# Mamba-style convolution block: the product of x and D computed by ScalarE out of PSUM, with a new order of the queues

**Profile.** The page is one execution under the profiler, slowest core; times in us unless marked ns, Lnnn a source line. Parts: engine busy times, 40 slices in busy tenths (PEclk is TensorE's granted clock), DMA queues, the critical chain, the costliest instruction groups (busy, mean ns, idle before and its releaser), DMA issues.

```text
span 4464.3 us, 107346 instructions
## 1 busy us (share of the span) xinstructions
PE 4133.3 (93%) x40782; PEld 3523.2 (79%) x40782; DVE 3974.8 (89%) x7184; ACT 3057.8 (68%) x4483; POOL 3876.8 (87%) x2758
## 2 busy tenths in 40 slices
PE   0289999999999999999999999999999999999997
PEld 0268888888888888888888888888888888888886
DVE  8789999999999999999999999999999999999992
ACT  0067777777777777777776777777777777777774
POOL 0179999999999999999999999999999999999986
PEclk9889999999999999999999999999999999999998
DMA  9301111111111111111111111111111111111101
GB/s 389 124 17 39 40 32 39 40 36 37 40 38 35 39 40 31 39 40 40 34 40 39 33 39 40 32 39 40 40 34 40 39 33 39 40 32 40 41 25 33
DMA packets 114762, 212.76 MB, mean 48 GB/s; under 512 B 19664, under 2 KB 86096, under 8 KB 111184
## 3 DMA queue, kind: packets, MB, share of 16 engines
q1 hardware_dynamic: 114256, 205.90, 15.2%
HBM read 155.50 MB, written 50.33 MB: 46 GB/s over the span
## 4 chain that ended last, share of the span: by engine, by line
PE 89%; DVE 7%; issue 2%; DMA 1%; POOL 1%; ACT 0%; SPq 0%; DVEq 0%; POOLq 0%; ACTq 0%
PE conv L1108 21%; PE shared L1152 18%; PE shared L1108 18%; PE ybank L1247 9%; PE shared L1204 5%; PE ybank L1228 5%; PE shared L1194 4%; PE shared L1125 3%; PE shared L1260 2%; PE shared L1214 2%; DVE yboth L777 2%; DVE acc L829 2%; DVE acc L833 1%; PE shared L1181 1%; PE shared L1185 1%
## 5 line engine op out<-in xcount | busy, mean ns | idle before, releaser
L401 POOL TENSOR_TENSOR R<-dAs,cst 128x1024 fp32r<-128x1024 f32 x384 | 788.0, 2052 | 242.3 <-PE shared L1204 201.8
L829 DVE SCALAR_TENSOR_TENSOR acc<-conv,wcv,acc 128x504 f32<-128x504 f32 x1152 | 807.1, 728 | 79.1 <-PE conv L1108 73.7
L833 DVE SCALAR_TENSOR_TENSOR acc<-conv,wcv,acc 128x504 f32<-128x504 f32 x1152 | 801.6, 732 | 4.6
L480 POOL TENSOR_TENSOR yboth<-ya,yboth 128x512 f32<-128x512 f32 x384 | 492.9, 1284 | 69.6 <-ACT ya L556 63.4
L487 POOL TENSOR_TENSOR ylo<-yboth,yhi 128x768 fp32r<-128x768 f32 x256 | 471.9, 1855 | 61.9 <-ACT yhi L565 61.9
L424 POOL TENSOR_TENSOR L<-L,G 128x512 f32<-128x512 f32 x384 | 495.9, 1298 | 15.5 <-ACT L L655 8.7
L1108 PE MATMUL conv<-xhi,win_lo 128*128 128x512 f32 (+1 forms) x1344 | 409.4, 413 | 44.6 <-DVE xlo L979 24.0
L556 ACT ACTIVATE ya<-shared,bet,gam 128x512 f32<-128x512 f32 x384 | 298.0, 776 | 176.4 <-POOL yboth L480 120.0
L1247 PEld LDWEIGHTS ybank<-Xboth,L 64*64 64x64 f32 x12288 | 374.0, 135 | 42.0 <-issue 34.2
L1247 PE MATMUL ybank<-Xboth,L 64*64 64x64 f32 x12288 | 400.4, 220 | 0.0
L565 ACT ACTIVATE yhi<-yboth 128x768 fp32r<-128x768 f32 x256 | 209.7, 843 | 275.3 <-PE shared L1152 216.6
(11 more groups left out here) (133 smaller groups left out, 10734.7 us busy)
## 6 DMA issues: line engine op xcount, KB each, us to landing
xt<-in_x_channels_dram SPq DMA_DIRECT2D x64, 768.0 KB, 4.7
xres<-in_x_dram SPq DMA_DIRECT2D x512, 96.0 KB, 2.5
out_dram<-xres SPq DMA_DIRECT2D x512, 96.0 KB, 2.2
yboth<-in_x_channels_dram SPq DMA_DIRECT2D x8, 2048.0 KB, 9.8
acc<-in_x_channels_dram SPq DMA_DIRECT2D x8, 2048.0 KB, 9.7
Xboth<-in_x_channels_dram SPq DMA_DIRECT2D x8, 2048.0 KB, 9.8
yboth<-in_L_conv_W_in_dram SPq DMA_DIRECT2D x2, 790.0 KB, 9.2
Xboth<-in_W_out_dram SPq DMA_DIRECT2D x1, 1152.0 KB, 9.1
```

The costliest lines, as they stand in the source:

```text
L401: pool.tensor_tensor(R[:, :, :, :].rearrange("p s h l -> p (s h) l"), a, tri.unsqueeze(1).to_broadcast([128, 16, W]), ALU.mult).then_inc(s ...
L480: pool.tensor_tensor(yz[:, m], ya[:, :], yz[:, m], ALU.mult).then_inc(sem["yp"], 1)
L829: return dve.scalar_tensor_tensor(out=a[:, :, 1:W], in0=s3[:, :, 0:W - 1], scalar=weight(ky, 0), in1=a[:, :, 1:W], op0=ALU.mult, op1=ALU.add)
L833: return dve.scalar_tensor_tensor(out=a[:, :, 0:W - 1], in0=s3[:, :, 1:W], scalar=weight(ky, 2), in1=a[:, :, 0:W - 1], op0=ALU.mult, op1=A ...
```

**Starting point.**

| | before |
|---|---|
| measured, median of 3 | 4467.96 us |
| profiled execution, its time | 4466.11 us |
| its span in the trace | 4464.3 us |
| TensorE matmul busy | 4133.3 us (93%) |
| VectorE busy | 3974.8 us (89%) |
| GpSimd busy | 3876.8 us (87%) |
| ScalarE busy | 3057.8 us (68%) |
| chain that ended last | PE 89%, DVE 7%, issue 2% |

**Computes.**

```python
u = groupnorm(x, 32 groups)                    # over H, W and the channels of a group
z, xBC, dt = split(u @ W_in)                   # 384 -> 768 | 800 | 12
dt = softplus(dt + dt_bias)
xBC = silu(depthwise_conv3x3(xBC) + b_conv)    # 800 channels
xin, Bs, Cs = split(xBC)                       # 768 (12 heads of 64) | 16 | 16
# state space scan in chunks of 64 tokens (one image row), per head, A = -exp(A_log)
y_diag = sum_s (C_l . B_s) * exp(segsum(A dt))[l, s] * (xin * dt)_s
y_off  = exp(cumsum(A dt)) * (C . state)       # state carried from row to row
y = y_diag + y_off + xin * D_param             # D_param: one number per head
y = layernorm(y) * gamma + beta
out = x + (y * silu(z)) @ W_out                # 768 -> 384
```

**Modification.**

`take_x` now writes the copy of x to `Xd`, and `x_dt` multiplies it there by dt in place. `x_D` on GpSimd is gone. The new `times_D` on ScalarE reads the same PSUM bank a second time and writes x times D to `Xtok`, with one activation for each of the 12 heads of a row. The bank of x tokens is given back after `times_D`. The semaphore `xr` counts the copies, `xk` the products with D, and `xD` is gone. The operations in the queues of SyncE, GpSimd, ScalarE, VectorE and TensorE stand in a new order, with a new FILLS; none of the other operations is changed, added or removed. The new orders of GpSimd, SyncE and VectorE are left out here.

```diff
@@ -106,22 +106,22 @@
     cet_mm=3, yo_mm=3, y_mm=6, st_mm=3,
     sz=6, ya=6, xh=1, dtv=1, du=3, de=1, bc_act=2, xc_act=6, xk=6, L=6, cet=3, sbd=3, yh=4, bg=7,
     xl=1, tap=42, tapb=14, dch=15, gb=3, yv=6, bst=12, ss=3, agg=4, yn=4, ot=4,
-    xn=2, R=6, Mv=6, be=3, ce=3, xd=3, xD=3, sd=3, rs=4, yp=6, ylo=4,
+    xn=2, R=6, Mv=6, be=3, ce=3, xd=3, xr=6, sd=3, rs=4, yp=6, ylo=4,
 )
 
 
 
 FILLS = [
-    ("yT", 5, 2, "ya", 6), ("xk", 2, 1, "xk", 3), ("st", 0, 1, "ss", 1), ("df", 2, 1, "L", 3),
-    ("xk", 3, 1, "xk", 4), ("out", 0, 2, "ot", 1), ("out", 1, 2, "ot", 2), ("z", 0, 1, "sz", 1),
-    ("z", 1, 1, "sz", 2), ("df", 3, 1, "L", 4), ("z", 2, 1, "sz", 3), ("xk", 4, 1, "xk", 5),
-    ("z", 3, 1, "sz", 4), ("z", 4, 1, "sz", 5), ("z", 5, 1, "sz", 6), ("xk", 5, 1, "xk", 6),
-    ("df", 4, 1, "L", 5), ("cet", 2, 1, "cet", 3), ("df", 5, 1, "L", 6), ("out", 2, 2, "ot", 3),
-    ("st", 1, 1, "ss", 2), ("dtT", 0, -1, "dch", 1), ("df", 0, 0, "L", 1), ("se", 0, 0, "de", 1),
-    ("bcg", 0, 0, "gb", 3), ("out", 3, 2, "ot", 4), ("df", 1, 0, "L", 2), ("yT", 0, 1, "ya", 1),
-    ("yT", 1, 1, "ya", 2), ("cet", 0, 0, "cet", 1), ("yT", 2, 1, "ya", 3), ("st", 2, 1, "ss", 3),
-    ("yT", 3, 1, "ya", 4), ("xk", 0, 0, "xk", 1), ("xk", 1, 0, "xk", 2), ("yT", 4, 1, "ya", 5),
-    ("cet", 1, 0, "cet", 2),
+    ("cet", 0, 1, "cet", 1), ("yT", 2, 2, "ya", 3), ("st", 2, 2, "ss", 3), ("yT", 3, 2, "ya", 4),
+    ("yT", 4, 2, "ya", 5), ("yT", 5, 2, "ya", 6), ("cet", 1, 1, "cet", 2), ("st", 0, 1, "ss", 1),
+    ("xk", 2, 1, "xk", 3), ("df", 2, 1, "L", 3), ("xk", 3, 1, "xk", 4), ("out", 0, 2, "ot", 1),
+    ("out", 1, 2, "ot", 2), ("z", 0, 1, "sz", 1), ("df", 3, 1, "L", 4), ("z", 1, 1, "sz", 2),
+    ("z", 2, 1, "sz", 3), ("z", 3, 1, "sz", 4), ("z", 4, 1, "sz", 5), ("z", 5, 1, "sz", 6),
+    ("xk", 4, 1, "xk", 5), ("df", 4, 1, "L", 5), ("st", 1, 1, "ss", 2), ("df", 5, 1, "L", 6),
+    ("xk", 5, 1, "xk", 6), ("dtT", 0, -1, "dch", 1), ("cet", 2, 1, "cet", 3), ("out", 2, 2, "ot", 3),
+    ("se", 0, 0, "de", 1), ("df", 0, 0, "L", 1), ("xk", 0, 0, "xk", 1), ("df", 1, 0, "L", 2),
+    ("bcg", 0, 0, "gb", 3), ("out", 3, 2, "ot", 4), ("xk", 1, 0, "xk", 2), ("yT", 0, 1, "ya", 1),
+    ("yT", 1, 1, "ya", 2),
 ]
 TENANT = [(name, n, t - lag, reader, k) for t in range(-3, H + 3) for name, n, lag, reader, k in FILLS
...
@@ -429,20 +429,10 @@
                     return
                 slot = (r.parity + g) % 2
                 wait(pool, "dch", r, 12)
-                wait(pool, "xk", r, 2 * g + 2)
-                wait(pool, "st_mm", r, g - 1)
-                wait(pool, "y_mm", r, 2 * g - 2)
+                wait(pool, "xr", r, 2 * g + 2)
                 w = dt[:, r.parity, :, 4 * g:4 * g + 4].unsqueeze(3).to_broadcast([128, PR, 4, HD])
-                pool.tensor_tensor(Xd[:, slot].rearrange("p a (h d) -> p a h d", h=4),
-                                   Xtok[:, slot].rearrange("p a (h d) -> p a h d", h=4), w, ALU.mult).then_inc(sem["xd"], 1)
-
-            def x_D(r, g):
-                if not r.exists():
-                    return
-                xv = Xtok[:, (r.parity + g) % 2].rearrange("p a (h d) -> p a h d", h=4)
-                wait(pool, "xd", r, g + 1)
-                w = Dp[:, 4 * g:4 * g + 4].unsqueeze(1).unsqueeze(3).to_broadcast([128, PR, 4, HD])
-                pool.tensor_tensor(xv, xv, w, ALU.mult).then_inc(sem["xD"], 1)
+                v = Xd[:, slot].rearrange("p a (h d) -> p a h d", h=4)
+                pool.tensor_tensor(v, v, w, ALU.mult).then_inc(sem["xd"], 1)
 
             def decay_state(r, g):
...
@@ -629,11 +616,25 @@
                     return
                 g = j // 2
                 wait(act, "xk_mm", r, j + 1)
-                wait(act, "yv", r, 2 * g - 2)
-                wait(act, "xd", r, g - 1)
+                wait(act, "st_mm", r, g - 1)
+                wait(act, "y_mm", r, 2 * g - 2)
                 src = bank_of("xk", j, r)[:, :].rearrange("p (a c) -> p a c", a=PR)
-                act.activation(Xtok[:, (r.parity + g) % 2, :, 128 * (j % 2):128 * (j % 2) + 128], src,
-                               ACT.Copy).then_inc(sem["xk"], 1)
+                act.activation(Xd[:, (r.parity + g) % 2, :, 128 * (j % 2):128 * (j % 2) + 128], src,
+                               ACT.Copy).then_inc(sem["xr"], 1)
+
+            def times_D(r, j):
+
+                if not r.exists():
+                    return
+                g = j // 2
+                wait(act, "xr", r, j + 1)
+                wait(act, "yv", r, 2 * (g - 1))
+                src = bank_of("xk", j, r)[:, :].rearrange("p (a c) -> p a c", a=PR)
+                for h in range(2 * j, 2 * j + 2):
+                    at = 64 * (h % 4)
+                    last = act.activation(Xtok[:, (r.parity + g) % 2, :, at:at + 64], src[:, :, 64 * (h % 2):64 * (h % 2) + 64],
+                                          ACT.Copy, scale=Dp[:, h:h + 1])
+                last.then_inc(sem["xk"], 1)
 
...
@@ -682,61 +683,65 @@
 
             act.wait_ge(s_init, 6)
             for j, k, n, t, r, q, o in steps():
-                for m in range(0, 3):
+                exp_decay(r, 0)
+                take_x(r, 0)
+                exp_decay(r, 1)
+                softplus_exp(t)
+                times_D(r, 0)
+                silu_conv(r, 1)
+                begin_row(t, 1)
+                take_x(r, 1)
+                for m in range(0, 4):
                     ln_normalise(q, m)
-                exp_decay(r, 1)
-                ln_normalise(q, 3)
-                decays(r)
-                begin_row(t, 0)
                 affine(q, 0)
-                silu_conv(r, 0)
+                times_D(r, 1)
+                state_blocks(r, 0)
                 affine(q, 1)
                 take_cet(r, 0)
+                begin_row(t, 2)
                 affine(q, 2)
-                begin_row(t, 1)
-                silu_conv(r, 1)
+                silu_conv(r, 2)
                 affine(q, 3)
-                take_x(r, 0)
-                take_x(r, 1)
+                state_blocks(r, 1)
                 affine(q, 4)
-                silu_conv(r, 2)
-                begin_row(t, 2)
+                begin_row(t, 3)
+                affine(q, 5)
+                silu_conv(r, 3)
                 take_cet(r, 1)
-                affine(q, 5)
                 take_x(r, 2)
                 gated_high(q, 0)
                 gated_high(q, 1)
-                silu_conv(r, 3)
-                begin_row(t, 3)
+                times_D(r, 2)
                 exp_decay(r, 2)
+                state_blocks(r, 2)
+                take_x(r, 3)
+                silu_conv(r, 4)
+                begin_row(t, 4)
+                times_D(r, 3)
                 gated_high(q, 2)
-                take_x(r, 3)
                 gated_high(q, 3)
                 gate(r, 0)
-                silu_conv(r, 4)
-                gate(r, 1)
-                begin_row(t, 4)
                 exp_decay(r, 3)
-                gate(r, 2)
-                gate(r, 3)
+                for m in range(1, 4):
+                    gate(r, m)
+                begin_row(t, 5)
+                x_hi(n)
+                gate(r, 4)
+                take_x(r, 4)
+                gate(r, 5)
+                times_D(r, 4)
                 silu_conv(r, 5)
-                take_x(r, 4)
-                state_blocks(r, 1)
-                gate(r, 4)
-                x_hi(n)
-                gate(r, 5)
-                begin_row(t, 5)
-                take_x(r, 5)
                 exp_decay(r, 4)
-                state_blocks(r, 2)
                 take_dt(n)
                 exp_decay(r, 5)
                 take_cet(r, 2)
                 begin_row(n, BC)
+                take_x(r, 5)
+                times_D(r, 5)
                 silu_bc(t)
-                softplus_exp(n)
-                state_blocks(t, 0)
-                exp_decay(t, 0)
+                silu_conv(t, 0)
+                decays(t)
+                begin_row(n, 0)
 
...
@@ -943,7 +948,7 @@
                     return
                 slot = (r.parity + g) % 2
                 wait(dve, "y_mm", r, 2 * g + 2)
-                wait(dve, "xD", r, g + 1)
+                wait(dve, "xk", r, 2 * g + b + 1)
                 wait(dve, "yT_mm", r.back(1), 2 * g + 2)
                 at = 256 * g + 128 * b
...
@@ -1273,57 +1275,55 @@
 
             for j, k, n, t, r, q, o in steps():
                 conv_input(t, 3)
+                c_channels(r, 0)
+                y_transposed(q, 2)
+                scan_state(q, 2)
+                y_from_state(r, 0)
+                y_transposed(q, 3)
+                y_transposed(q, 4)
+                y_in_row(r, 0, 0)
                 y_transposed(q, 5)
+                y_in_row(r, 0, 1)
+                c_channels(r, 1)
+                scan_state(r, 0)
+                conv_input(t, 4)
                 x_tokens(r, 2)
-                y_in_row(r, 0, 0)
-                y_in_row(r, 0, 1)
-                scan_state(r, 0)
```

(208 more changed lines are left out.)

**Outcome.** The edit cost 2.1% of the run time.

The changed kernel takes 4563.43 us, the median of 4 runs (4561.14 to 4564.32), against 4467.41 us before: a ratio of 1.0213, 95% interval 1.02 to 1.0226. It is slower by 96 us, where 4411 us was forecast.

A forecast was written before the change was run, and what follows sets the result against it. TensorE was taken to set the pace, at 65.3 us a row. From 4468 us, removing the residual's bank wait won 97 and new waits took back 40, giving 4411 us, range 4362 to 4500.

The forecast's parts named there:

- the wait for the residual's bank would go: On TensorE, `c_channels` waits 1.5 us a row for the bank `residual` holds; the new order probably removes it, about 97 us.
- new waits would give back only a third to a half of it: New waits at other banks, with four in-order queues at 82 to 98%, take back 40 of the 97 us.
- the move does not act on TensorE's work, and the order does so only through waits: Neither GpSimd's 5.7 us less nor ScalarE's 6.0 us more a row touches TensorE's work; only the order lies on the path.
- The sizes of the moved work: Twelve ScalarE activations of 503 ns, 6.0 us a row; `x_D` off GpSimd, 5.7 us a row; table loads stay at eight.
- The strongest way to the other side: ScalarE hands over L, x tokens or CET late; TensorE waits 1 us a row more, 4532 us; slower by over 0.2%: 0.28.

**Why the prediction was wrong.**

**The measured outcome and its cause.** The kernel went from 4467.4 to 4563.4 us, since each of the 64 image rows takes 67.14 us in place of 65.57. About half of this, 0.79 us, is TensorE waiting longer for VectorE in the new order: from the end of one convolution (tile 1) to the residual that frees a bank, VectorE works through 15.8 us with almost no gap, and TensorE has 13.7 us of work meanwhile. In the old order the same two points lay 2.5 us of VectorE's work apart, with 1.06 us of TensorE's. The other half, 0.75 us, is TensorE doing the same matmuls in a costlier order. That this stretch sets the time of a row is shown by a run: with 0.85 us less of VectorE's time in it the row was 0.84 us shorter, and the kernel took 4505.4 us against 4559.2 with all else equal (the layer norm's activations cut to one column in both). The second half is read from the traces. With the split halves of the in-row product put together again the matmuls took 0.63 us a row less, where 0.64 was worked out beforehand, but the kernel took 4600.3 us, since a new wait of 1.2 us a row came. So no run gave the 0.75 us back, and that half is not shown by a time. The move of the product itself is not the cause in this order: with ScalarE's products cut to four elements a partition and nothing added to GpSimd, the kernel took 4562.2 us. The new order with the product left on GpSimd was not run.

**That the wait for the residual's bank would go: right.** It was 1.5 us a row, and the product that it held up now starts with almost no idle time ahead of it.

**That new waits would give back only a third to a half of it: wrong, and the step that failed.** They took back more than all: 2.54 us a row by the ends of the products, against 1.75 before. The third to a half rested on how full the queues were, and on no row. The prediction took the wait as a gap that goes away with the order, and did not follow VectorE's queue, which the new order fills between the same two hand-overs. In fact that queue set three times at once: the last taps ahead of a convolution, the statistics of the layer norm, and the residual. With the layer norm's activations cut to one column the wait for it vanished, yet the kernel took 4559.2 us, since 1.0 us a row of waiting for the residual's bank came in its place. With a 2.1 us convolution put ahead of the transposes, to fill the wait, it took 4622.8 us. With the last two taps of tile 0 put ahead of one of tile 1 on VectorE it took 4681.3 us: ScalarE's queue held the layer norm behind an operation that needed the delayed tap, a row took 1.0 us more, and in 28 rows TensorE's granted clock also fell to half for a few microseconds, which cost another 55 us or so.

**That the move does not act on TensorE's work, and the order does so only through waits: the first part was right, the second wrong.** In the new order the same 40,782 matmuls a launch cost 0.75 us a row more; the sum had no term for it. A convolution of 2.09 us took 2.24 to 2.30 us behind a product of another array shape, three times a row where it was once, and two groups of 64x64 products that took 2.01 us whole were split into twice 1.08 us. The Trainium skill, "TensorEngine Tiling (Array Packing)", Key Properties, has the rule that a change of the tiling mode drains TensorE; these numbers agree with it.

**The sizes of the moved work: right.** ScalarE's products took 471 ns each where 503 was assumed, and its table loads stayed at eight a row. In the new order they had no weight: cut from 5.7 to 1.6 us a row, they left the kernel at 4562.2 us. The 5.4 us a row taken from GpSimd won nothing either: it waited longer for TensorE's decay products, 549 us over the launch against 202.

**The strongest way to the other side, that ScalarE hands over late, 4532 us: right in sign, wrong in what is late.** The operations named (decay matrices, x tokens, CET) were in time in the new order. TensorE does wait 0.9 us a row for ScalarE's layer norm, but that waits for VectorE's statistics in turn. What was named is what the move does in the old order: with the products placed close behind the copies and nothing else changed, TensorE waited 1.2 us a row more for ScalarE, and the kernel took 4577.1 us. The new order avoids those waits and pays for it elsewhere. Whether some third order keeps both the move and the old row time stays open.

**What to carry to other kernels.**

Where four in-order queues run close to full, a wait in the trace names the constraint that came last, not the only one: measure how late the next ones are before counting the wait as a gain (here the next was under 0.1 us a row behind: relieving the first won 4 us over 64 rows). Compare the work that each engine has between two hand-overs, 15.8 us against 13.7 here, rather than busy shares over the whole run, 87% for VectorE and 92% for TensorE. Count changes of TensorE's array shape when its queue is reordered, and keep products of one shape together where the other queues allow it: here that took 0.63 us a row off TensorE's work and brought a new wait of 1.2 us.

**What the runs showed of the hardware that was not expected.**

An operation of VectorE and one of GpSimd stretch each other. The subtraction `xlo` (128x1536, two operands in SBUF) took 1.76 us in all ten rows read of the changed kernel. With the halves of the in-row product put together on TensorE it took 2.97 us in all ten: there a GpSimd product of 1.90 us had begun 0.55 us before it (2040.05 against 2040.60). In the changed kernel it was the GpSimd product, begun after it, that took longer:

```profile
2022.68 1.76 DVE L984 TENSOR_TENSOR xlo<-xt,xhi 128x1536 fp32r<-128x1536 f32 x1 [1.48 <-ACT xhi L560]
...
2023.40 2.80 POOL L401 TENSOR_TENSOR R<-dAs,cst 128x1024 fp32r<-128x1024 f32 x1 [4.56 <-PE shared L1206]
```

The one that starts first keeps its time, and the other takes longer by about what was left of the first: 2022.68 + 1.76 - 2023.40 = 1.04 us of overlap against 0.90 us more, and 2040.05 + 1.90 - 2040.60 = 1.35 against 1.21. The Trainium skill, "SBUF — State Buffer", section "SBUF: two separate sides", describes a pair of ports that VectorE and GpSimd hold by turns, for the whole of an instruction. By that rule the later one is blocked until the first is done, and both runs agree to within 0.15 us. So a product on TensorE moved by about a microsecond decided which of the two paid, and cost 1.2 us a row.
